# Four score maxima of the first batch set between the last projections, on a pair of PSUM banks that single-buffered value and gate columns leave free

## The chip, the cores and the metric

The kernel runs on one core of a Trainium2 chip. The metric is the device time of one execution in microseconds (us), as the median of several runs of the same program. Before the change that is 878.25 us (three runs, 877.59 to 878.86).

The engines are called as in the profile: PE is TensorE (PEld its weight loads), DVE is VectorE, ACT is ScalarE, POOL is GpSimd and SP is SyncE, which here issues nearly all DMAs of the stage in question. "L743" is line 743 of the kernel before.

## The reference

Two layers work on x of 16 batches x 256 tokens x 128 features, float32. Each layer normalises the rows, computes an attention `s` and a gated mixture of experts `g` from the same rows, and returns `x + s * silu(g)`. For the change only the first layer's attention matters, and within it what is done ahead of its softmax:

```python
xn = layernorm(x)
Q, K, V = (proj(W, b) for W, b in ((Wq, bq), (Wk, bk), (Wv, bv)))   # 16 heads of 8
scores = einsum('bhqd,bhkd->bhqk', Q, K) / sqrt(8) + rel_bias[:, clip(q - k)]
out = einsum('bhqk,bhkd->bhqd', softmax(scores), V) @ Wo.T + bo
```

The expert half of the layer needs, of the same normalised rows, the gate logits (8 columns) and the product with a shared matrix (128 columns).

## The kernel before, in words

Every engine has its own program, written by hand, and the programs meet in semaphores: `wait_ge` on one engine, `then_inc` on the other. An engine works strictly in the order of its program. The helper `staged` (line 113) writes a software pipeline: for i = 0, 1, 2, ... it calls each stage with batch i - lag, in the order in which the stages are listed.

**The projection stage** (`pre_pe`, `pre_act`, `pre_dve`) goes over the 16 batches of 256 tokens. For one batch b:

- PE transposes the rows (`transposes`, L729) and ACT copies them to SBUF (`transposed`, L1117).
- PE multiplies by the query and key weights into bank 6 or 7 (`project`, L736), and then by the value, gate and shared weights (264 columns, L743) into the pair of banks 2 and 3 for even batches, 4 and 5 for odd ones. `wide[1]` is the pair 2 and 3, `wide[2]` the pair 4 and 5, `wide[0]` the pair 0 and 1, of which the transposes use a part. Ahead of L743 stand three waits, for the copies that empty the pair: DVE's logits (`lg`) and values (`v`) and ACT's shared part (`sh`). The counters begin at 2, so `b + 1` means that batch b - 2 has been emptied.
- ACT scales queries and keys (`projected`, L1122 and L1123), waits until the DMA stores of batch b - 3 have left the ring of three buffers (`stored`), and copies the high bf16 pieces (L1132). Behind this it copies the shared part of batch b - 1 (`keep_shared`, L1136). For batch 15 the order is other: shared parts of 14 and 15 first, then the high pieces.
- DVE copies logits and values (`logits`, L1429, L1430) and then splits queries and keys into three bf16 pieces (`split`, L1419 to L1423). SP stores the pieces (`store_pieces`, L402, three DMAs a batch) and, between the stores of batches 8 to 12, loads the stacks of pieces for the first two batches of attention (`load_stacks`, four DMAs for each half of a batch).

**The maxima.** The attention works in eight steps t, each with two heads. Softmax needs the maximum of each score row first. `max_scores` (PE, L775 and L781) adds the bias and the products of a step into a pair of banks, 1024 columns, and `reduce_maxima` (DVE, L1646) reduces them to four columns. For batch 0 all eight steps stand between the projection stage and the attention; PE alternates between `wide[0]` and `wide[1]`, and waits from the third on for the reduction of the step before last. After t = 5 PE transposes the first four maxima (`transpose_maxima`, L794), ACT copies them (L1185), and SP places them as an additional row of the query stack (`place_maxima`, L420); this SP does only when the stores of all 16 batches have landed. `exp_scores` (L806), the first matmul of the attention proper, waits for that row. From batch 1 on, the maxima of a batch are made during the attention of the batch before.

```python
            pe.wait_ge(s_ba, 16)
            pe.wait_ge(a["init"], 3)
            for t in range(NPAIR):
                max_scores(0, 0, 0, t)
                if t == 5:
                    transpose_maxima(0, 0)
            attend(0, 0, 0, back=0)
```

After the attention come the experts of the first layer and the whole second layer; the change does not touch them.

Of the kernel before, what the change touches and what calls it, by code (L numbers as in the profile page):

```python
# [6 lines left out]
NB, S, D = 16, 256, 128  # L7
# [28 lines left out]
MID1 = 19  # L36
AHEAD = 3
TURN = {0: 0, 1: 1, 2: 2, 3: 3, 5: 4, 6: 5, 7: 6, 8: 7}
TD = ND * S // P
# [112 lines left out]
def build(nc, x, wpack, vectors, shb, relb, wcat0, wcat1, out):  # L152
# [10 lines left out]
    with ctx:  # L163
# [155 lines left out]
        block = ctx.enter_context(nc.Block())  # L319


        def turned_bank(b):
# [393 lines left out]
        def _(pe):  # L716
# [4 lines left out]
            def pre_pe():  # L721

                m = pre[0]

                def transposes(b, u, turn):
                    pe.wait_ge(m["xs"], b + 1)
                    pe.wait_ge(m["xT"], b + 1)
                    for j in range(2):
                        last = tr(bank[u][:, j * P:(j + 1) * P], one(xn_sb[0], b * 2 + j)[:, 0:D], ident[:, :])  # L729
                    last.then_inc(m["T"], 1)  # L730

                def project(b, u, turn):
                    pe.wait_ge(m["xT"], b + 3)
                    pe.wait_ge(m["qkf"], b + 1)
                    for i in range(2):
                        last = mm(bank[6 + u][:, i * S:(i + 1) * S], wqk_sb[:, i * D:(i + 1) * D], xT[u][:, :],  # L736
                                  start=True, stop=True)
                    last.then_inc(m["qkv"], 1)
                    pe.wait_ge(m["lg"], b + 1)
                    pe.wait_ge(m["v"], b + 1)  # L740
                    pe.wait_ge(m["sh"], b + 1)
                    for j in range(2):
                        last = mm(bank[2 + 2 * u + j][:, 0:VGS], xT[u][:, j * P:(j + 1) * P], vgs_sb, start=True, stop=True)  # L743
                    last.then_inc(m["gs"], 1)

                staged([(transposes, 1), (project, 2)])

# [6 lines left out]

            pre_pe()
            for name in ("xT", "qkf", "v", "lg", "sh"):
                pe.wait_ge(pre[0][name], NB + 2)


            a = A0  # L760
# [5 lines left out]

            def max_scores(n, u, turn, t):

                if t % 4 == 0:
                    pe.wait_ge(a[f"stk{u}{t // 4}"], turn * 64 + 64)  # L770
                if not isinstance(n, int) or n or t >= 2:
                    pe.wait_ge(a["Ared"], n * NPAIR + (t - 1))
                for e in range(2):
                    b_ = biasA[:, head(t, e), :]
                    mm(PA[t % 2][:, e * 2 * S:(e + 1) * 2 * S], turnb[:, :],  # L775
                       bass.AP(tensor=b_.tensor, offset=b_.offset, ap=[list(b_.ap)[0], [P, 2], [1, S]]),
                       start=True, stop=False)
                for c in range(2):
                    qt = 1 - c
                    for e in range(2):  # L780
                        last = mm(PA[t % 2][:, (2 * e + c) * S:(2 * e + c + 1) * S], qst[u][pair_rows(e, TROWS), place(t), qt * P:(qt + 1) * P],  # L781
                                  kst[u][pair_rows(e, TROWS), place(t), :], start=False, stop=c == 1)
                last.then_inc(a["A"], 1)
# [99 lines left out]

            pe.wait_ge(s_ba, 16)
            pe.wait_ge(a["init"], 3)
            for t in range(NPAIR):
                max_scores(0, 0, 0, t)
                if t == 5:
                    transpose_maxima(0, 0)
            attend(0, 0, 0, back=0)  # L890
# [205 lines left out]
        def _(act):  # L1096
# [14 lines left out]
            def pre_act():  # L1111
# [22 lines left out]
                def keep_shared(b, u, turn):  # L1134
                    act.wait_ge(m["v"], b + 3)
                    A(some(sh_sb, b * 2, 2), wide[1 + u][:, :].rearrange("p (j c) -> p j c", j=2)[:, :, D + E0:VGS], ACT.Copy  # L1136
                      ).then_inc(m["sh"], 1)
# [214 lines left out]
        def _(dve):  # L1352
# [40 lines left out]
            def finish_stats(done=None, lo=0, hi=T):  # L1393
# [12 lines left out]
                if done:  # L1406
                    dve.sem_inc(done, 1)

            def pre_dve(l, ne):
                m = pre[l]  # L1410
# [14 lines left out]
                def logits(b, u, turn):  # L1425
                    dve.wait_ge(m["gs"], b + 3)
                    dst = some(lg, b * 2, 2)[:, :, 0:ne]
                    vg = wide[1 + u][:, :].rearrange("p (j c) -> p j c", j=2)
                    V.tensor_copy(dst, vg[:, :, D:D + E0]).then_inc(m["lg"], 1)  # L1429
# [4 lines left out]

                staged([(logits, 3), (split, 3)])

# [204 lines left out]

            def reduce_maxima(n, t):
                dve.wait_ge(a["A"], n * NPAIR + (t + 1))
                if t % 4 == 0 and (not isinstance(n, int) or n):
                    dve.wait_ge(a["mT"], n * 2 + (t // 4 - 1))
                V.tensor_reduce(nmax[:, :, 2 * place(t):2 * place(t) + 2].rearrange("p c e -> p e c"),  # L1646
                                wide[t % 2][:, :].rearrange("p (e c k) -> p e c k", e=2, c=2),
                                AX.X, ALU.max, negate=True).then_inc(a["Ared"], 1)

            def add_bias(b, t):  # L1650
# [52 lines left out]

            for t in range(NPAIR):
                reduce_maxima(0, t)
# [327 lines left out]
```

## Time and profile before

| | |
|---|---|
| median of three runs | 878.25 us (877.59 to 878.86) |
| the profiled execution, its own time | 884.24 us |
| its span, first to last instruction | 882.2 us |
| mean granted clock of PE | 0.909 |
| busy share of PE, DVE, ACT, POOL | 83%, 65%, 55%, 52% |
| projection stage | until about 72.5 us |
| maxima of batch 0 | 70.5 to 83.4 us |

How to read it: the rows come from one profiled execution. A row of a timeline has the start, the time in us, engine, line, operation, the tiles written and read with their shape, and how many instructions the row joins; in brackets stands how long the engine had been idle before it and what ended that. A joined row's time runs from its first start to its last end. Instructions of ACT and DVE overlap a little at their ends, so that from start to start it is less than the time of one. The granted clock is 1.00 at 2.4 GHz and 0.50 at 1.2 GHz.

### The profile page before, as it was taken

To read this page: it belongs to the slowest core of one execution; us is meant where nothing else is said; L and a number is where in the kernel's file an instruction comes from. 1 tells how busy PE (TensorE), PEld (TensorE's weight loads), DVE (VectorE), ACT (ScalarE), POOL (GpSimd) and SP (SyncE) were. 2 spreads that over 40 slices of the span, in tenths; PEclk is the share of its full clock that TensorE was granted. 3 is DMA by queue.
4 is the path that set the end of the run, shared out by engine and by line. 5 is a ranking of instruction groups with operands and counts; after the bars stand their busy time and mean duration, and the time that the engine had idled before them with its cause. 6 is when DMAs were issued, how large, how long until landed. Compare 5 with 4: busy or idle time off the path is not lost. (4 is left out here: it accounts for less than half of the span.)

```text
span 882.2 us, 16891 instructions
## 1 busy us (share of the span) xinstructions
PE 730.6 (83%) x5338; PEld 493.3 (56%) x5338; DVE 569.6 (65%) x1292; ACT 486.1 (55%) x919; POOL 454.5 (52%) x398
## 2 busy tenths in 40 slices
PE   0977796879899999978999889899978667999880
PEld 0751131223233233337889778798867556999780
DVE  7768989778888788853433366756373655463344
ACT  0752574558787778775445538568720135455450
POOL 7911443458888888892544535400025653455451
PEclk9987797779999999979999999999975779999995
DMA  8994451012232222135788786540001321677956
GB/s 252 326 283 142 157 158 49 25 55 88 82 90 69 83 88 87 55 106 154 225 249 255 236 269 199 173 126 1 1 16 37 127 77 37 188 218 219 288 154 181
DMA packets 115377, 124.09 MB, mean 141 GB/s; under 512 B 10608, under 2 KB 97312, under 8 KB 115328
## 3 DMA queue, kind: packets, MB, share of 16 engines
q1 hardware_dynamic: 107200, 106.71, 40.5%
q0 software_dynamic: 8128, 16.78, 5.4%
q8 instruction: 24, 0.39, 0.2%
q14 instruction: 25, 0.20, 0.1%
HBM read 82.50 MB, written 40.81 MB: 140 GB/s over the span
## 5 line engine op out<-in xcount | busy, mean ns | idle before, releaser
L690 POOL DMA_INDIRECT yg_dram<-work x138 | 137.4, 996 | 164.5 <-DVE work L1753 133.5
L1263 ACT ACTIVATE work<-wide,work 128x256 f32<-128x256 f32 x324 | 130.1, 474 | 114.2 <-PE wide L902 111.6
L1646 DVE TENSOR_REDUCE work<-wide 128x4 bf16<-128x1024 f32 x128 | 156.8, 1226 | 35.0 <-PE wide L781 25.1
L913 PE MATMUL wide<-work 128*128 128x128 f32 x1296 | 158.7, 276 | 0.0
L913 PEld LDWEIGHTS wide<-work 128*128 128x128 f32 x1296 | 152.6, 193 | 0.8 <-ACT work L1263 0.3
L902 PE MATMUL wide<-xT,work 128*128 128x256 f32 x552 | 132.6, 383 | 11.0 <-issue 7.6
L654 POOL TENSOR_TENSOR work<-work,biasT 128x1024 f32<-128x1024 f32 x32 | 75.6, 2364 | 75.4 <-ACT work L1201 74.8
L902 PEld LDWEIGHTS wide<-xT,work 128*128 128x128 f32 x552 | 99.7, 191 | 25.7 <-issue 12.3
L654 POOL TENSOR_TENSOR yy<-yy,biasT 128x1024 f32<-128x1024 f32 x32 | 75.7, 2364 | 35.8 <-ACT yy L1201 35.3
L1208 ACT ACTIVATE yy<-yy 128x1024 f32<-128x1024 f32 x64 | 67.5, 1055 | 40.1 <-DVE yy L1655 38.6
L775 PE MATMUL wide<-biasA,turnb 128*128 128x512 bf16 x256 | 86.0, 421 | 3.2 <-ACT bufC L1136 2.9
L806 PE MATMUL wide<-work 49*128 49x256 bf16 x512 | 53.7, 290 | 42.1 <-DVE yy L1655 17.5
L1208 ACT ACTIVATE work<-work 128x1024 f32<-128x1024 f32 x64 | 67.3, 1052 | 17.0 <-DVE work L1655 17.0
L646 POOL DMA_INDIRECT xg_dram<-bufC,sloti x52 | 50.3, 968 | 38.1 <-issue 12.9
L646 POOL DMA_INDIRECT xg_dram<-bufB,sloti x64 | 63.0, 984 | 13.5 <-issue 12.8
L1725 DVE COPY xT<-wide 128x256 f32<-128x256 f32 x69 | 29.1, 422 | 56.5 <-PE wide L924 40.3
L806 PEld LDWEIGHTS wide<-work 49*128 49x128 bf16 x512 | 15.0, 96 | 89.8 <-issue 31.1
L1750 DVE TENSOR_TENSOR work<-wide,work 128x256 f32<-128x256 f32 x69 | 29.2, 423 | 40.2 <-PE wide L913 39.3
L781 PE MATMUL wide<-work 48*128 48x256 bf16 x512 | 54.4, 294 | 0.0
L781 PEld LDWEIGHTS wide<-work 48*128 48x128 bf16 x512 | 15.0, 96 | 62.5 <-issue 62.5
L1655 DVE TENSOR_TENSOR yy<-wide,biasT 128x1024 f32<-128x1024 f32 x32 | 39.1, 1221 | 9.8 <-PE wide L806 9.8
L823 PE MATMUL wide<-yy,work 128*25 128x256 f32 x512 | 43.1, 431 | 2.1 <-ACT yy L1208 1.7
(288 smaller groups left out, 1206.9 us busy)
## 6 DMA issues: line engine op xcount, KB each, us to landing
work<-in_wcat SPq DMA_DIRECT2D x73, 578.0 KB
work<-stk_dram SPq DMA_DIRECT2D x128, 96.0 KB
xg_dram<-empty SPq DMA_DIRECT2D x35, 260.0 KB, 2.6
work<-xg_dram SPq DMA_DIRECT2D x69, 130.0 KB
stk_dram<-yy SPq DMA_DIRECT2D x16, 384.0 KB, 3.0
stk_dram<-yy SPq DMA_DIRECT2D x16, 256.0 KB, 3.1
yy<-yg_dram SPq DMA_DIRECT2D x8, 512.0 KB, 6.4
biasT<-ext_dram SPq DMA_DIRECT2D x1, 3072.0 KB
```

What stands on the lines that cost most here:

```text
L646: g.indirect_dma_start(out=xg_dram[l], out_offset=bass.IndirectOffsetOnAxis(ap=sloti[k][:, t:t + 1].bitcast(u32), axis=0), in_=xn_sb[l][:, ...
L654: g.tensor_tensor(sc, sc, bass.AP(tensor=bt.tensor, offset=bt.offset + S - 1, ap=[list(bt.ap)[0], [4 * BW, 2], [P, 2], [-1, S]]), ALU.add) ...
L690: g.indirect_dma_start(out=yg_dram[l], out_offset=bass.IndirectOffsetOnAxis(ap=yid[v][:, s_:s_ + 1].bitcast(u32), axis=0), in_=yb[u][:, s_ ...
L775: mm(PA[t % 2][:, e * 2 * S:(e + 1) * 2 * S], turnb[:, :], bass.AP(tensor=b_.tensor, offset=b_.offset, ap=[list(b_.ap)[0], [P, 2], [1, S]] ...
L781: last = mm(PA[t % 2][:, (2 * e + c) * S:(2 * e + c + 1) * S], qst[u][pair_rows(e, TROWS), place(t), qt * P:(qt + 1) * P], kst[u][pair_row ...
L806: last = mm(PB[:, (2 * e + k) * S:(2 * e + k + 1) * S], kst[u][pair_rows(e), place(t), k * P:(k + 1) * P], qst[u][pair_rows(e), place(t), ...
L823: last = mm(PO[32 * i:32 * i + VCOLS, 0:S], vaug[u][:, k, h // 2, lo:lo + VCOLS], scores[t % NSC][:, at:at + S], start=(gr % 2 == 0 and k ...
L902: last = mm(HP[u][c // 2][:, (c % 2) * TS:(c % 2 + 1) * TS], wb[v][:, c * P:(c + 1) * P], rows, start=True, stop=True)
L913: last = mm(YP[u][:, s_ * D:(s_ + 1) * D], hb[u][:, c, s_ * P:(s_ + 1) * P], wb[v][:, HID + c * D:HID + (c + 1) * D], start=(c == 0), stop ...
L1208: A(scores[t], scores[t], ACT.Exp).then_inc(a["E"], 1)
L1263: A(hb[u][:, c, :], bank[2 + 2 * u + c // 2][:, (c % 2) * TS:(c % 2 + 1) * TS], ACT.Gelu, bias=wb[v][:, bc:bc + 1]).then_inc(m["gelu"], 1)
L1646: V.tensor_reduce(nmax[:, :, 2 * place(t):2 * place(t) + 2].rearrange("p c e -> p e c"), wide[t % 2][:, :].rearrange("p (e c k) -> p e c k ...
```

## The change

Batches 0 to 10 use the two pairs of banks for value, gate and shared columns in turn, as before. From batch 11 on (`LONE`) all use the pair 2 and 3, and the waits ahead of L743 ask for the batch just before. The pair 4 and 5 then takes the score tiles t = 0 to 3 of batch 0 (`EARLY` = 4), one after the other: a new stage `first_maxima` stands on PE behind the projection of batches 12, 13, 14 and 15, and on DVE behind their split. PE's matmuls of tile t wait for the reduction of tile t - 1, as there is one pair. Behind the projection stage PE first transposes the four maxima and then makes tiles 4 to 7 in the old pairs; DVE reduces these four. `reduce_maxima` moves up in the DVE program so that the new stage can call it.

```diff
--- before.py
+++ after.py
@@ -35,6 +35,8 @@
 GATED = ((0,), (1,), (2,), (3, 4))
 MID1 = 19
 AHEAD = 3
+LONE = 11
+EARLY = 4
 TURN = {0: 0, 1: 1, 2: 2, 3: 3, 5: 4, 6: 5, 7: 6, 8: 7}
 TD = ND * S // P
 NDJ = ND * E1
@@ -318,6 +320,9 @@
 
         block = ctx.enter_context(nc.Block())
 
+
+        def gated(b):
+            return wide[1 + b % 2 if b < LONE else 1]
 
         def turned_bank(b):
             return bank[b % 2 if b == 1 or b >= NB // 2 else 0]
@@ -736,14 +741,22 @@
                         last = mm(bank[6 + u][:, i * S:(i + 1) * S], wqk_sb[:, i * D:(i + 1) * D], xT[u][:, :],
                                   start=True, stop=True)
                     last.then_inc(m["qkv"], 1)
-                    pe.wait_ge(m["lg"], b + 1)
-                    pe.wait_ge(m["v"], b + 1)
-                    pe.wait_ge(m["sh"], b + 1)
+                    for name in ("lg", "v", "sh"):
+                        pe.wait_ge(m[name], b + (1 if b < LONE else 2))
                     for j in range(2):
-                        last = mm(bank[2 + 2 * u + j][:, 0:VGS], xT[u][:, j * P:(j + 1) * P], vgs_sb, start=True, stop=True)
+                        last = mm(gated(b)[:, j * 512:j * 512 + VGS], xT[u][:, j * P:(j + 1) * P], vgs_sb, start=True, stop=True)
                     last.then_inc(m["gs"], 1)
 
-                staged([(transposes, 1), (project, 2)])
+                def first_maxima(b, u, turn):
+                    t = b - (NB - EARLY)
+                    if t >= 0:
+                        if t == 0:
+                            pe.wait_ge(s_ba, 16)
+                        else:
+                            pe.wait_ge(A0["Ared"], t)
+                        max_scores(0, 0, 0, t, wide[2])
+
+                staged([(transposes, 1), (project, 2), (first_maxima, 2)])
 
             def route_pe(l, ne, prefix, total):
                 n, lo = (T - FIRST[l]) * ne, FIRST[l] * ne
@@ -752,11 +765,6 @@
                 mm(prefix[:, 0:n], below[:, :], rt[3][:, lo:lo + n], start=True, stop=True)
                 mm(total[:, 0:n], ones[:, :], rt[3][:, lo:lo + n], start=True, stop=True).then_inc(rou[l]["cum"], 1)
 
-            pre_pe()
-            for name in ("xT", "qkf", "v", "lg", "sh"):
-                pe.wait_ge(pre[0][name], NB + 2)
-
-
             a = A0
             PA, PB, PO, PX = wide[0:2], wide[2], bank[6], bank[7]
             PXh = PX.bitcast(bf16)
@@ -764,21 +772,22 @@
             def pair_rows(e, n=STK):
                 return slice(e * HALF, e * HALF + n)
 
-            def max_scores(n, u, turn, t):
-
+            def max_scores(n, u, turn, t, early=None):
+
+                into = early if early is not None else PA[t % 2]
                 if t % 4 == 0:
                     pe.wait_ge(a[f"stk{u}{t // 4}"], turn * 64 + 64)
-                if not isinstance(n, int) or n or t >= 2:
+                if early is None and (not isinstance(n, int) or n or t >= 2):
                     pe.wait_ge(a["Ared"], n * NPAIR + (t - 1))
                 for e in range(2):
                     b_ = biasA[:, head(t, e), :]
-                    mm(PA[t % 2][:, e * 2 * S:(e + 1) * 2 * S], turnb[:, :],
+                    mm(into[:, e * 2 * S:(e + 1) * 2 * S], turnb[:, :],
                        bass.AP(tensor=b_.tensor, offset=b_.offset, ap=[list(b_.ap)[0], [P, 2], [1, S]]),
                        start=True, stop=False)
                 for c in range(2):
                     qt = 1 - c
                     for e in range(2):
-                        last = mm(PA[t % 2][:, (2 * e + c) * S:(2 * e + c + 1) * S], qst[u][pair_rows(e, TROWS), place(t), qt * P:(qt + 1) * P],
+                        last = mm(into[:, (2 * e + c) * S:(2 * e + c + 1) * S], qst[u][pair_rows(e, TROWS), place(t), qt * P:(qt + 1) * P],
                                   kst[u][pair_rows(e, TROWS), place(t), :], start=False, stop=c == 1)
                 last.then_inc(a["A"], 1)
 
@@ -881,12 +890,13 @@
                         pe.wait_ge(a["onT"], 1)
                         route_pe(0, E0, PX[:, 0:T * E0], PX[:, T * E0:2 * T * E0])
 
-            pe.wait_ge(s_ba, 16)
+            pre_pe()
+            for name in ("xT", "qkf", "v", "lg", "sh"):
+                pe.wait_ge(pre[0][name], NB + 2)
             pe.wait_ge(a["init"], 3)
-            for t in range(NPAIR):
+            transpose_maxima(0, 0)
+            for t in range(EARLY, NPAIR):
                 max_scores(0, 0, 0, t)
-                if t == 5:
-                    transpose_maxima(0, 0)
             attend(0, 0, 0, back=0)
             attend(1, 1, 1, back=1)
             with pe.Fori(0, NB // 2 - 2) as it:
@@ -1133,7 +1143,7 @@
 
                 def keep_shared(b, u, turn):
                     act.wait_ge(m["v"], b + 3)
-                    A(some(sh_sb, b * 2, 2), wide[1 + u][:, :].rearrange("p (j c) -> p j c", j=2)[:, :, D + E0:VGS], ACT.Copy
+                    A(some(sh_sb, b * 2, 2), gated(b)[:, :].rearrange("p (j c) -> p j c", j=2)[:, :, D + E0:VGS], ACT.Copy
                       ).then_inc(m["sh"], 1)
 
                 def shared(b, u, turn):
@@ -1406,6 +1416,15 @@
                 if done:
                     dve.sem_inc(done, 1)
 
+            def reduce_maxima(n, t, early=None):
+                into = early if early is not None else wide[t % 2]
+                dve.wait_ge(A0["A"], n * NPAIR + (t + 1))
+                if t % 4 == 0 and (not isinstance(n, int) or n):
+                    dve.wait_ge(A0["mT"], n * 2 + (t // 4 - 1))
+                V.tensor_reduce(nmax[:, :, 2 * place(t):2 * place(t) + 2].rearrange("p c e -> p e c"),
+                                into[:, :].rearrange("p (e c k) -> p e c k", e=2, c=2),
+                                AX.X, ALU.max, negate=True).then_inc(A0["Ared"], 1)
+
             def pre_dve(l, ne):
                 m = pre[l]
 
@@ -1425,14 +1444,18 @@
                 def logits(b, u, turn):
                     dve.wait_ge(m["gs"], b + 3)
                     dst = some(lg, b * 2, 2)[:, :, 0:ne]
-                    vg = wide[1 + u][:, :].rearrange("p (j c) -> p j c", j=2)
+                    vg = gated(b)[:, :].rearrange("p (j c) -> p j c", j=2)
                     V.tensor_copy(dst, vg[:, :, D:D + E0]).then_inc(m["lg"], 1)
                     V.tensor_copy(some(vall, b * 2, 2), vg[:, :, 0:D]).then_inc(m["v"], 1)
                     if b == NB - 1:
                         dve.wait_ge(m["qkf"], NB + 2)
                         V.memset(bank[6][:, :], 0.0).then_inc(A0["init"], 1)
 
-                staged([(logits, 3), (split, 3)])
+                def first_maxima(b, u, turn):
+                    if b >= NB - EARLY:
+                        reduce_maxima(0, b - (NB - EARLY), wide[2])
+
+                staged([(logits, 3), (split, 3), (first_maxima, 3)])
 
             def router_logits(h):
                 lo, hi = h * T // 2, (h + 1) * T // 2
@@ -1638,14 +1661,6 @@
 
 
             a = A0
-
-            def reduce_maxima(n, t):
-                dve.wait_ge(a["A"], n * NPAIR + (t + 1))
-                if t % 4 == 0 and (not isinstance(n, int) or n):
-                    dve.wait_ge(a["mT"], n * 2 + (t // 4 - 1))
-                V.tensor_reduce(nmax[:, :, 2 * place(t):2 * place(t) + 2].rearrange("p c e -> p e c"),
-                                wide[t % 2][:, :].rearrange("p (e c k) -> p e c k", e=2, c=2),
-                                AX.X, ALU.max, negate=True).then_inc(a["Ared"], 1)
 
             def add_bias(b, t):
                 dve.wait_ge(a["B"], b * NPAIR + (t + 1))
@@ -1701,7 +1716,7 @@
                     elif t == 3 and back:
                         normalise_outputs(b - 1)
 
-            for t in range(NPAIR):
+            for t in range(EARLY, NPAIR):
                 reduce_maxima(0, t)
                 if t == 4:
                     route_shift(0)
```

## Rows read from the trace of the kernel before

**Rows 1.** Windows: stretch, busy us and count of each engine, granted clock, DMA share, GB/s
```profile
59.60:66.40 6.80, 5.34 (x12) 3.20 (x10) 3.10 (x9) 2.83 (x8) 0.00 (x0) 0.50 1.06 279
66.40:69.80 3.40, 1.13 (x4) 0.68 (x4) 2.46 (x6) 1.23 (x4) 0.00 (x0) 1.00 1.07 368
69.80:80.00 10.20, 9.38 (x38) 1.68 (x38) 8.29 (x10) 1.09 (x3) 0.00 (x0) 0.50 0.54 180
80.00:90.00 10.00, 7.03 (x55) 1.91 (x54) 8.77 (x8) 4.97 (x7) 3.51 (x2) 1.00 0.14 53
```

**Rows 2.** Timeline of ACT, 50 to 72 us
```profile
57.17 0.63 ACT L1132 ACTIVATE yy<-work 128x512 bf16<-128x512 f32 x1 [2.73 <-DMA stk_dram<-yy]
57.70 0.37 ACT L1136 ACTIVATE bufC<-wide 128x256 f32<-128x256 f32 x1
...
58.23 0.48 ACT L1122 ACTIVATE work<-wide,more 128x256 f32<-128x256 f32 x1
58.59 0.49 ACT L1123 ACTIVATE work<-wide,packed 128x256 f32<-128x256 f32 x1
...
69.40 0.66 ACT L1136 ACTIVATE bufC<-wide 128x256 f32<-128x256 f32 x2 [2.17 <-DMA stk_dram<-yy]
```

**Rows 3.** Timeline of DVE, 66 to 86 us
```profile
67.94 0.17 DVE L1429 COPY lg<-wide 128x16 f32<-128x16 f32 x1
68.03 0.41 DVE L1430 COPY yy<-wide 128x256 f32<-128x256 f32 x1
...
70.61 0.69 DVE L1419 TENSOR_TENSOR work<-work,yy 128x512 f32<-128x512 f32 x1 [1.58 <-ACT yy L1132]
...
71.79 0.69 DVE L1423 TENSOR_TENSOR yy<-work,yy 128x512 bf16<-128x512 f32 x1
...
79.90 3.49 DVE L1646 TENSOR_REDUCE work<-wide 128x4 bf16<-128x1024 f32 x3
```

**Rows 4.** Timeline of PE, 66 to 84 us
```profile
75.19 1.03 PE L775 MATMUL wide<-biasA,turnb 128*128 128x512 bf16 x2
76.16 0.61 PE L781 MATMUL wide<-work 48*128 48x256 bf16 x4
...
79.71 0.37 PE L794 MATMUL wide<-identb,work 128*8 128x128 bf16 x2
80.01 0.61 PE L775 MATMUL wide<-biasA,turnb 128*128 128x512 bf16 x2
80.56 0.39 PE L781 MATMUL wide<-work 48*128 48x256 bf16 x4
...
83.05 0.39 PE L806 MATMUL wide<-work 49*128 49x256 bf16 x4 [0.94 <-DMA work<-work]
```

**Rows 5.** Timeline of PE, 24 to 60 us (value and gate matmuls of batches 12 and 13)
```profile
53.58 1.13 PE L743 MATMUL wide<-packed,xT 128*128 128x264 f32 x4 [0.27 <-ACT bufC L1136]
54.54 0.38 PE L729 MATMUL wide<-ident,bufB 128*128 128x128 f32 x2
54.76 1.03 PE L736 MATMUL wide<-xT,packed 128*128 128x256 f32 x4
58.21 1.13 PE L743 MATMUL wide<-packed,xT 128*128 128x264 f32 x4 [2.42 <-ACT bufC L1136]
```

**Rows 6.** Timeline of PE, 55 to 72 us (batches 14 and 15)
```profile
62.54 2.10 PE L743 MATMUL wide<-packed,xT 128*128 128x264 f32 x4 [1.41 <-ACT bufC L1136]
64.43 1.91 PE L736 MATMUL wide<-xT,packed 128*128 128x256 f32 x4
66.53 1.13 PE L743 MATMUL wide<-packed,xT 128*128 128x264 f32 x4 [0.18 <-ACT bufC L1136]
```

**Rows 7.** The stores of pieces, 28 to 80 us: issue times in ns, landing
```profile
L402 SPq DMA_DIRECT2D stk_dram<-yy x48: 372/493/1577, 28.6 to 73.4; - x48
...
DMA to landing us min/median/max: 2.5/3.1/4.6
```

**Rows 8.** Timeline of SP's queue, 0 to 95 us: placing of the maxima
```profile
80.58 7.07 SPq L420 DMA_DIRECT2D work<-work  x4
```

## The prediction

> **What bounds the kernel now.** I read the busy time and granted clock of the stretch round the change first, then the order of ScalarE (ACT), of TensorE (PE) and of VectorE (DVE) there, and last the first wait of the attention stage. The change touches 50 to 84 us only; everything later waits for what this stretch hands over.
>
> From 56 to 72 us no engine is full: in [rows 1] the DMA share is above 1 up to 69.8 us while PE, DVE and ACT are each idle for a good part. In [rows 2] ACT's copy of the high pieces of batch 12 (57.17, line 1132) had waited 2.73 us for the stores of batch 9, which free its ring buffer. Three batches later the two copies of the shared part (69.40) stand behind the same kind of wait, now for the stores of batch 12. From 57.17 to 69.40 that is 12.23 us for three batches, 4.08 us each (the copies for batches 13 and 14, at 61.49 and 65.48, wait in the same way). So the last projections go at the pace of the stores, and PE and DVE have holes; into these the change puts the four maxima.
>
> From 72.4 us on it is otherwise: the last pieces end at 72.48 (71.79 + 0.69), and then DVE reduces eight score tiles one after the other until 83.39 [rows 3]. The attention of batch 0 begins at 83.05, when its first matmul is released by the DMA that places the first four maxima [rows 4]. From the last pieces to there: 10.57 us. This is the stretch from which the four are taken.
>
> **What the change takes away.** Four of the eight maxima leave the stretch after 72.48. At the lower of PE's two clock levels one costs PE 0.97 + 0.61 = 1.58 us (75.19 to 76.16, and its end); at the higher level 0.55 + 0.39 = 0.94 (80.01 to 80.56) [rows 4]. DVE needs 3.49 / 3 = 1.16 us for one reduction [rows 3]. So four are worth 4.6 to 6.3 us here. No DMA is added or removed; the queue of SyncE keeps its order: stack loads, stores, then the placing of the maxima.
>
> **What it adds.** The early maxima write to the pair of banks 4 and 5, and the value and gate columns of batches 11 to 15 have the pair 2 and 3 alone. So PE's value and gate matmuls of batch b (line 743) must now wait until the copies out of batch b-1 are done, where they waited for b-2. The last of these copies is ACT's shared part (line 1136). On ACT it stands behind the projections and the high pieces of batch b itself, that is, behind a result of PE's matmuls just ahead. Behind the waiting matmul on PE are queued the maximum, the transposes of the next batch but one, and the query and key matmuls of the next batch, on which ACT waits. That closes a circle in every batch:
>
> Shared copy 0.37 (57.70); PE starts 0.14 later (58.07 to 58.21); value and gate matmuls 0.96 (53.58 to 54.54); the transposes 0.22 (54.54 to 54.76); the maximum 0.94; query and key matmuls 1.03 (54.76); ACT's two projections 0.36 + 0.49 = 0.85 (58.23, 58.59); the high pieces to the next shared copy 0.53 (57.17 to 57.70). Sum 5.04 us, from [rows 2, 4, 5], against 4.08 now. PE idles 1.9 us of each such turn, in one piece. DVE does its 0.50 of logits and values (67.94 to 68.44), its 1.87 of splitting (70.61 to 72.48) and one reduction beside it: 3.5 us [rows 3], hidden by the circle. The wait of the first maximum for the stacks costs nothing as I read it: they are issued ahead of the stores of batch 9 on the same queue, those let ACT go at 57.17, and PE comes to the maximum at 59.3. If a load came late, PE would stand by that much: some 1.5 us, were it as far behind as the longest store landing of [rows 7] is behind the median (4.6 and 3.1); I take none.
>
> With the higher clock throughout, the chain is: the shared copy of batch 11 stays at 57.70, so the value and gate matmuls at 58.21 are now those of batch 12, where they were those of batch 13. (Those of batch 11 go to 53.58, where batch 12 stood; that delay ends in ACT's wait for the stores up to 57.17.) Shared copies of 12 at 62.74, of 13 at 67.78. The next turn has no transposes (0.22 less) and at the end no high pieces (0.53 less): copy of 14 at 72.07. Then 0.37 + 0.14 to the value and gate matmuls of 15 at 72.6 (now 66.53 [rows 6]), 1.13 for them, 0.50 logits and values, 0.37 shared copy, 0.63 high pieces, 1.87 splitting: last pieces at 77.1, which is 4.6 us later than now.
>
> From there two ways lead to the first attention matmul. By the maxima: fourth reduction 1.2, the transposes, behind which PE holds the fifth maximum, 0.3 (79.71 to 80.01), fifth maximum 0.94, two reductions 2.3 (and the router's small one between them), the eighth maximum 0.94: 82.8, some tenths more with the router's [rows 3, 4]. By the stores: three issues of 0.49, the last landing 2.5 to 3.1 us after its issue [rows 7], so the rows may be placed at 80.6 to 81.2, and 2.47 us from that issue to PE's start (80.58 to 83.05) [rows 4, 8]: 83.1 to 83.7. I take 83.5 against 83.05 now: **+0.5 us**. The four maxima saved and the longer circle are nearly equal, if the clock holds.
>
> **The clock.** It hardly can. Now it is at 0.50 (the lower level) from 59.6 to 66.4 and from 69.8 to 80.0 [rows 1]. It fell after PE had idled 2.42 us to 58.21 [rows 5], and again after the idle time that begins at 67.7, when PE had ended batch 15 [rows 6]; it rose at 66.4 after a stretch without a gap over 0.2 us that begins at 62.54 [rows 6]. In the first fall nothing changes: the same idle time ends at 58.21. And each turn then has 1.9 us without matmul. At present a fall is hidden under the stores; in the circle each PE step lies on the path. At the lower level a turn is 0.37 + 0.14 + 1.89 (62.54 to 64.43) + 0.44 (transposes, twice 0.22, an estimate) + 1.58 + 1.91 + 0.85 + 0.53 = 7.71 us [rows 2, 4, 6]. If the level were low from 59.6 to the end, the shared copies of 12, 13, 14 would come at 64.5 (its value and gate matmuls still run at the higher level), 72.2 and 78.9, the last pieces at 84.9, the fifth maximum would end at 88.0 and three more 1.58 apart: first attention matmul 92.7, **+9.7 us**. PE would then work 5.8 us on end in each turn, as it did before the rise at 66.4, so part of the time comes back at the higher level. The idle time of a turn, 1.9 us, lies between the 0.94 before 83.05 [rows 4], in a stretch that kept the higher level, and the 2.42 before 58.21, after which it was lost; the two rows are about as far from it, so I take the middle of +0.5 and +9.7: **+5.1 us**.
>
> The Trainium skill, "TensorE: Matmul & The Clock Gate" ("A second HAM failure mode: psum-queue depth-cycling"), tells of a kernel whose PE idles briefly between groups while it goes round PSUM banks, so that the clock swings between its levels. By that rule the whole change would cost near +5; without it, +0.5. The rows show both behaviours, as said above, and no run here yet shows this turn.
>
> What follows 83 us is the same program from the same hand-over: each wait there is for an earlier step, so I carry the shift to the end one to one. The profiled execution took 884.24 us with a span of 882.2, 6.0 above the median 878.25; I take the difference of the spans and add it to the median: 878.25 + 5.1 = 883.3 us.
>
> **Rivals.** First, the clock holds: +0.5, or +2.0 with a late stack load, so most likely no change to be seen: 878.8 us. For it: 80 to 90 us in [rows 1]. Against it: the fall that comes from the idle time before 58.21, which the change leaves.
>
> Second, faster: the stores set the pace after all. Were the stores to land more than 5.0 us apart, ACT would stand for them in both kernels, the circle would fit beneath, and the last pieces would stay near 72.5. The attention would then begin 6.4 us (83.5 less 77.1) after that, or up to 8 with the maxima at the lower level (four times 0.64 more, in part under the placing), where it takes 10.57 now; with 7.1, the middle: 878.25 - 3.5 = 874.8 us. It decides at 5.0 us per batch; 4.08 is measured, and with batches further apart the stores have less to wait for, not more. The DMA share above 1 speaks for it, the 0.96 us missing against it. The same page of the Trainium skill ("HAM oscillation — how this bites in real kernels") reports a matmul kernel in which double buffering in PSUM gave no further gain; by that, a single pair here would be free and this rival right. The trace speaks against it: even with two pairs, PE's wait of 2.42 us ended with ACT's shared copy [rows 5].
>
> Third, the lower clock holds nearly all through: up to 878.25 + 9.7 = 887.9 us. For it: it was low for 17.0 of the 20.4 us before 80.0 [rows 1].
>
> **How the numbers follow.** About 0.2% (1.8 us) is what a measurement of this kernel can tell from no change. Forecast and third rival together 0.70 (0.45 for +1.8 to +7, 0.25 for more), the clock that holds 0.20, the faster rival 0.10. So faster 0.10, same 0.20, slower 0.70. The range leaves out the faster rival and the topmost tenth: 877.5 to 888.0. It takes in both bounds, +0.5 and +9.7, and the stack load's 1.5 on the lower one.
>
> **What would show it.** Right: PE's line 743 for batches 12 to 15 each idle some 2 us, ended by ACT's line 1136, and not by DVE; shared copies 5 to 8 us apart; ACT's line 1132 no longer waits for the stores; last pieces at 77 to 85 us; only four reductions after them; first attention matmul at 83.5 to 92; granted clock at 0.5 in part of 59.6 to 85. Wrong: shared copies still 4.1 us apart, or the last pieces before 75 us; or a matmul of line 775 that waits for a stack load; or the attention starts later and the end does not, which would mean that something later takes the shift up.

## The result and the profile after

The changed kernel is slower: 884.85 us median of 19 runs against 877.92 of the kernel before, ratio 1.0085 with a 95% interval of 1.0063 to 1.0107, that is 5.5 to 9.4 us. Forecast were +5.1 us and a range up to +9.7.

In the lines after, L1142, L1146, L747, L784, L790, L803, L815, L407 and L425 are the old L1132, L1136, L743, L775, L781, L794, L806, L402 and L420. The timeline of ACT, to be read beside [rows 2]; the row at 58.69 is the high pieces of batch 12, the others are the shared copies of batches 10 to 14:

```profile
53.32 0.37 ACT L1146 ACTIVATE bufC<-wide 128x256 f32<-128x256 f32 x1
...
58.69 0.63 ACT L1142 ACTIVATE yy<-work 128x512 bf16<-128x512 f32 x1
59.23 0.37 ACT L1146 ACTIVATE bufC<-wide 128x256 f32<-128x256 f32 x1
...
65.94 0.37 ACT L1146 ACTIVATE bufC<-wide 128x256 f32<-128x256 f32 x1
...
72.65 0.37 ACT L1146 ACTIVATE bufC<-wide 128x256 f32<-128x256 f32 x1
...
78.40 0.38 ACT L1146 ACTIVATE bufC<-wide 128x256 f32<-128x256 f32 x1
```

From copy to copy it is 5.91, 6.71, 6.71 and 5.75 us, where the kernel before had about 4.1. None of the high pieces of batches 12 to 15 waits for a store any more (the bracket is missing at 58.69). PE, beside [rows 4 to 6]:

```profile
53.83 2.00 PE L747 MATMUL wide<-packed,xT 128*128 128x264 f32 x4 [2.51 <-ACT bufC L1146]
...
59.74 1.13 PE L747 MATMUL wide<-packed,xT 128*128 128x264 f32 x4 [2.01 <-ACT bufC L1146]
60.70 1.00 PE L784 MATMUL wide<-biasA,turnb 128*128 128x512 bf16 x2
...
66.45 1.13 PE L747 MATMUL wide<-packed,xT 128*128 128x264 f32 x4 [2.01 <-ACT bufC L1146]
...
73.16 1.13 PE L747 MATMUL wide<-packed,xT 128*128 128x264 f32 x4 [2.02 <-ACT bufC L1146]
...
78.93 2.10 PE L747 MATMUL wide<-packed,xT 128*128 128x264 f32 x4 [1.49 <-ACT bufC L1146]
...
85.70 0.37 PE L803 MATMUL wide<-identb,work 128*8 128x128 bf16 x2 [3.28 <-DVE work L1424]
...
91.53 0.39 PE L790 MATMUL wide<-work 48*128 48x256 bf16 x4
92.48 0.39 PE L815 MATMUL wide<-work 49*128 49x256 bf16 x4 [0.55 <-DMA work<-work]
```

In every turn PE stands 2.0 us (1.5 for batch 15), and ACT's shared copy ends it. The first early tile (60.70) follows its value and gate matmuls at once, so no stack load is late. The attention begins at 92.48 instead of 83.05. The end of the stage, DVE beside [rows 3] and SP beside [rows 8]:

```profile
83.72 0.69 DVE L1442 TENSOR_TENSOR yy<-work,yy 128x512 bf16<-128x512 f32 x1
84.33 1.23 DVE L1424 TENSOR_REDUCE work<-wide 128x4 bf16<-128x1024 f32 x1
87.69 1.23 DVE L1424 TENSOR_REDUCE work<-wide 128x4 bf16<-128x1024 f32 x1 [2.14 <-PE wide L790]
```

```profile
64.62 21.31 SPq L407 DMA_DIRECT2D stk_dram<-yy  x12
90.01 6.45 SPq L425 DMA_DIRECT2D work<-work  x3
```

The last pieces end at 84.41, 11.9 us later than before. DVE then has the fourth reduction and stands 2.14 us, as PE makes the fifth tile only behind the transposes of the first four maxima. SP places the maxima at 90.01, 5.60 us after the last pieces: the stores of batch 15 must have landed. PE ends its eighth tile at 91.92 and stands 0.55 us more for the placed row, so the two ways to the attention end close together. Last, the granted clock, beside [rows 1]:

```profile
50.00:55.00 5.00, 2.49 (x11) 1.79 (x9) 2.90 (x7) 3.01 (x8) 0.00 (x0) 0.89 1.03 267
55.00:60.00 5.00, 2.99 (x9) 2.04 (x9) 2.22 (x5) 2.12 (x5) 0.00 (x0) 0.77 1.10 315
...
65.00:70.00 5.00, 3.55 (x14) 2.15 (x15) 2.32 (x6) 1.59 (x4) 0.00 (x0) 0.76 0.76 199
...
75.00:80.00 5.00, 3.52 (x11) 2.07 (x8) 2.69 (x4) 1.22 (x3) 0.00 (x0) 0.50 0.47 157
```

The level swings between 60 and 75 us and is low from 75 to 90. The DMA share, above 1 before, falls below 0.8 from 65 us on: the stores no longer set the pace.

The span of this profiled execution is 879.3 us, less than the 882.2 before, although the attention begins 9.4 us later. Span less start of the attention is 799.1 us before and 786.8 after, and between 788 and 805 in the twelve profiles below, though the program from there on is the same. So a single span cannot judge a change of this size; the stage is read from the profiles and the time from the repeated runs.

### The profile page after: what moved, and what is told of

It reads as the page before. It is cut to its first block and busy times, and to the rows that moved or that the text cites. A ratio compares the mean times of both kernels' runs of the same rounds, so it can differ in the third digit from the quotient of the medians.

```text
span 879.3 us, 16891 instructions
## 1 busy us (share of the span) xinstructions
PE 728.8 (83%) x5338; PEld 492.2 (56%) x5338; DVE 568.1 (65%) x1292; ACT 486.6 (55%) x919; POOL 453.0 (52%) x398
## 5 line engine op out<-in xcount | busy, mean ns | idle before, releaser
L695 POOL DMA_INDIRECT yg_dram<-work x138 | 135.6, 983 | 160.9 <-DVE work L1768 126.1
L815 PE MATMUL wide<-work 49*128 49x256 bf16 x512 | 53.5, 290 | 40.6 <-DVE yy L1670 15.9
L784 PE MATMUL wide<-biasA,turnb 128*128 128x512 bf16 x256 | 85.6, 419 | 0.0
L815 PEld LDWEIGHTS wide<-work 49*128 49x128 bf16 x512 | 15.0, 96 | 86.8 <-issue 35.5
L790 PE MATMUL wide<-work 48*128 48x256 bf16 x512 | 54.2, 293 | 0.0
L790 PEld LDWEIGHTS wide<-work 48*128 48x128 bf16 x512 | 15.0, 96 | 62.2 <-issue 62.2
L1743 DVE TENSOR_TENSOR work<-work,spare 128x2 int32<-128x2 f32 x69 | 12.7, 185 | 53.7 <-DMA yg_dram<-work 47.3
```

What stands on the lines that cost most here:

```text
L695: g.indirect_dma_start(out=yg_dram[l], out_offset=bass.IndirectOffsetOnAxis(ap=yid[v][:, s_:s_ + 1].bitcast(u32), axis=0), in_=yb[u][:, s_ ...
L784: mm(into[:, e * 2 * S:(e + 1) * 2 * S], turnb[:, :], bass.AP(tensor=b_.tensor, offset=b_.offset, ap=[list(b_.ap)[0], [P, 2], [1, S]]), st ...
L790: last = mm(into[:, (2 * e + c) * S:(2 * e + c + 1) * S], qst[u][pair_rows(e, TROWS), place(t), qt * P:(qt + 1) * P], kst[u][pair_rows(e, ...
L815: last = mm(PB[:, (2 * e + k) * S:(2 * e + k + 1) * S], kst[u][pair_rows(e), place(t), k * P:(k + 1) * P], qst[u][pair_rows(e), place(t), ...
```

## The experiments

| run | ratio to the kernel before, 95% interval | attention begins, us |
|---|---|---|
| before | 1 | 83.1 |
| the change | 1.0085 (1.0063 to 1.0107) | 92.5 |
| e9, the change again | 1.0135 (1.0090 to 1.0181) | 91.1 |
| e1, shared copy first | 0.9989 (0.9960 to 1.0019) | 80.6 |
| e2, before with shared copy first | 1.0007 (0.9976 to 1.0037) | 82.0 |
| e3, single pair, no early maxima | 1.0083 (1.0044 to 1.0123) | 91.7 |
| e7, two early maxima | 1.0060 (1.0031 to 1.0088) | 86.4 |
| e4, idle times filled, all | 1.0094 (1.0066 to 1.0123) | 85.8 |
| e5 and e10, filled but for the tail | 1.0048 (1.0018 to 1.0078), 1.0038 (1.0003 to 1.0073) | 86.2, 85.4 |
| e6, before, filled | 0.9994 (0.9970 to 1.0018) | 83.6 |
| e11, only the tail filled | 1.0165 (1.0125 to 1.0205) | 92.1 |
| e12, e1 and later transposes | 0.9990 (0.9963 to 1.0018) | 80.3 |
| e8, e12 and maxima ahead of the stores' wait | 0.9948 (0.9923 to 0.9972) | 78.5 |

The runs e1 to e4, e5 to e8 and e9 to e12 were made together, each group on one chip.

**Is it the circle through ACT's order?** In e1 ACT copies the shared part of batch b-1 ahead of the projections of batch b; the early maxima and the single pair stay.

```diff
-                    if b == NB - 1:
-                        keep_shared(b - 1, 1 - u, 0)
-                        keep_shared(b, u, 0)
...
-                staged([(transposed, 1), (projected, 2), (shared, 3)])
+                staged([(transposed, 1), (shared, 3), (projected, 2)])
```

> ACT copies the shared part of batch b-1 ahead of the projections and high pieces of batch b, all else as in the changed kernel. Theory (the circle through ACT's order makes the turns long): the copy then waits only for DVE's values, the turns fall back to the stores' pace of about 4.1 us, the last pieces come at 73 to 75 us, the first attention matmul at 79 to 82, and the time is 1 to 4 us below the kernel before. Rival (one pair of banks, or the maxima's own work on PE and DVE, is too dear in itself, whatever ACT's order): turns of 6 us or more stay, first attention matmul after 88, time 5 us or more above the kernel before.

The high pieces on ACT in e1:

```profile
57.97 0.63 ACT L1139 ACTIVATE yy<-work 128x512 bf16<-128x512 f32 x1 [2.33 <-DMA stk_dram<-yy]
...
62.47 0.63 ACT L1139 ACTIVATE yy<-work 128x512 bf16<-128x512 f32 x1 [2.60 <-DMA stk_dram<-yy]
...
66.38 0.63 ACT L1139 ACTIVATE yy<-work 128x512 bf16<-128x512 f32 x1 [0.26 <-DMA stk_dram<-yy]
...
70.17 0.63 ACT L1139 ACTIVATE yy<-work 128x512 bf16<-128x512 f32 x1 [1.10 <-DMA stk_dram<-yy]
```

They wait for the stores again and follow at 4.5, 3.9 and 3.8 us; the last pieces end at 72.8 and the attention begins at 80.6, all as the theory had it. The cost of the change is gone, by a move on ACT alone. The gain over the kernel before that was expected, 1 to 4 us, does not show in the time: the interval holds 1. The same order in the kernel before (e2) does nothing that shows in the time, so it is the circle that it cures.

> The same new order of ACT in the kernel before, with two pairs and no early maxima. Theory (the stores set the pace there): no change, within 1.5 us of the kernel before, first attention matmul at 82 to 84. Rival (ACT's order alone is worth something): over 2 us faster.

**Is it the pair or the early maxima?** e3 keeps the single pair and puts all eight maxima behind the projections again; e7 is half of the change. In both the transposes of the maxima stand behind the sixth tile, as before.

```diff
-EARLY = 4
+EARLY = 0
...
-            transpose_maxima(0, 0)
+            pe.wait_ge(s_ba, 16)
             for t in range(EARLY, NPAIR):
                 max_scores(0, 0, 0, t)
+                if t == 5:
+                    transpose_maxima(0, 0)
```

> Value and gate columns on one pair from batch 11 on as in the changed kernel, but all eight maxima behind the projections as before. Theory: the circle stands without the maximum, 4.1 us at the higher clock and 6.1 at the lower, the tail of eight reductions is whole: last pieces at 74 to 80, first attention matmul at 85 to 91, time 2 to 8 us above the kernel before. Rival (the maxima between the projections are what costs, not the pair): no change against the kernel before.

Shared copies of batches 11 to 13 in e3:

```profile
59.44 0.37 ACT L1148 ACTIVATE bufC<-wide 128x256 f32<-128x256 f32 x1
...
65.69 0.37 ACT L1148 ACTIVATE bufC<-wide 128x256 f32<-128x256 f32 x1
...
71.32 0.37 ACT L1148 ACTIVATE bufC<-wide 128x256 f32<-128x256 f32 x1
```

Turns of 6.25 and 5.63 us without any maximum in them: the pair alone costs about as much as the whole change (1.0083 against 1.0085; the intervals are some 0.4 and 0.2% to either side). The rival falls; last pieces (82.0) and attention (91.7) come even a little later than expected. In the change the way from the last pieces to the attention is shorter than in e3 (8.1 us against 9.7), but its turns are longer, and the two come out even.

```diff
-LONE = 11
-EARLY = 4
+LONE = 13
+EARLY = 2
...
```

> Half of the change: only two maxima early, value and gate columns on one pair from batch 13 on, transposes of the maxima behind the sixth tile as before. Theory (every batch on one pair adds one long turn): shared copies 6 to 6.7 us apart for two turns instead of three, last pieces at 77 to 81, first attention matmul at 85 to 89, time 2 to 6 us above the kernel before. Rival (the cost is in the early maxima's tail, with the transposes ahead of the fifth tile): no more than 1 us above.

In e7 the shared copies of batches 12 to 14 are 6.25 and 4.41 us apart and the attention begins at 86.4, 3.3 us late; the time is 2.7 to 7.7 us above. As expected; the 6 to 6.7 held for one of the two turns only.

**How much is the clock?** Unused matmuls keep PE busy while it waits. Six of 512 columns stand ahead of each waiting L747 of batches 11 to 14, into the bank of the next query and key product, which overwrites them; in e4 eight more stand ahead of the transposes of the maxima.

```diff
+                    if b >= LONE and b < NB - 1:
+                        pe.wait_ge(m["qkf"], b + 2)
+                        fill(bank[7 - u], 6)
                     for name in ("lg", "v", "sh"):
...
             pe.wait_ge(a["init"], 3)
+            fill(bank[0], 8)
             transpose_maxima(0, 0)
```

> The changed kernel with matmuls whose results nothing uses in PE's idle times: six 512-column ones ahead of each waiting value and gate matmul of batches 11 to 14, eight ahead of the transposes of the maxima. Theory (half of the cost is PE's lower clock level after the idle times): granted clock above 0.9 from 56 to 80 us, turns of 5 to 5.6 us, last pieces at 77 to 80, first attention matmul at 84 to 87, time 1 to 4 us above the kernel before. Rival (the length of the circle at any clock): clock up, but turns stay at 6.6 us and the time 6 to 8 us above.

In e4 the level was 1.00 from 50 to 80 us, the turns took 5.13 us and the last pieces ended at 77.9: the stage did what the theory said. The time did not: at 1.0094 it is 5.8 to 10.8 us above the kernel before, where 1 to 4 were expected. e5 and e10 leave the eight out, e11 has these alone, e6 has the six in the kernel before, and e9 is the change beside e10 and e11 on one chip.

> As the run with filled idle times, but without the eight matmuls ahead of the transposes of the maxima; 24 unused matmuls are left. Theory (the clock lengthens the turns): turns of 5.1 us and last pieces at 77 to 79 as there, first attention matmul at 85 to 88, held by the landing of the last stores, time 2 to 5 us above the kernel before. Rival (filling costs as much later as it saves here): first attention matmul as early, but time 7 us or more above.

> The same 24 unused matmuls in the kernel before, ahead of its value and gate matmuls of batches 11 to 14. Control for the filling itself. Theory: the stores set the pace there, last pieces at 72 to 73, first attention matmul at 82 to 83.5, time within 1.5 us of the kernel before. Rival (filling costs something later, whatever the stage does): 3 us or more above with an unchanged stage.

> The changed kernel once more, as the measure for the next two on the same chip. Theory: shared copies 6 to 6.8 us apart, last pieces at 82 to 85, first attention matmul at 90 to 93, 5 to 9 us above the kernel before.

> The 24 unused matmuls ahead of the waiting value and gate matmuls, beside the changed kernel on one chip. Theory (PE's lower level after its idle times is part of the cost): first attention matmul 4 to 7 us ahead of the changed kernel's, time 2 to 5 us below it, and still 2 to 5 above the kernel before. Rival (the clock in this stage does not reach the end): time within 1 us of the changed kernel.

> Only the eight unused matmuls ahead of the transposes of the maxima, in the changed kernel. Theory (they were not needed: the landing of the last stores holds the attention): first attention matmul within 1 us of the changed kernel's, time within 1.5 us of it. Rival (they cost something, which would say why the run with both sorts gained nothing): 2 us or more above the changed kernel.

Shared copies of batches 11 to 14 in e9, and then in e10:

```profile
59.17 0.37 ACT L1146 ACTIVATE bufC<-wide 128x256 f32<-128x256 f32 x1
...
67.00 0.37 ACT L1146 ACTIVATE bufC<-wide 128x256 f32<-128x256 f32 x1
...
72.14 0.37 ACT L1146 ACTIVATE bufC<-wide 128x256 f32<-128x256 f32 x1
...
78.16 0.39 ACT L1146 ACTIVATE bufC<-wide 128x256 f32<-128x256 f32 x1
```

```profile
57.67 0.37 ACT L1154 ACTIVATE bufC<-wide 128x256 f32<-128x256 f32 x1
...
62.81 0.37 ACT L1154 ACTIVATE bufC<-wide 128x256 f32<-128x256 f32 x1
...
67.94 0.37 ACT L1154 ACTIVATE bufC<-wide 128x256 f32<-128x256 f32 x1
...
72.35 0.39 ACT L1154 ACTIVATE bufC<-wide 128x256 f32<-128x256 f32 x1
```

Windows of e10 (columns as in [rows 1]):

```profile
55.00:60.00 5.00, 4.11 (x23) 2.13 (x21) 2.83 (x8) 2.13 (x5) 0.00 (x0) 1.00 1.02 297
60.00:65.00 5.00, 4.28 (x24) 2.42 (x22) 3.23 (x7) 2.13 (x5) 0.00 (x0) 1.00 1.02 280
65.00:70.00 5.00, 4.28 (x24) 2.37 (x22) 3.23 (x6) 2.13 (x5) 0.00 (x0) 1.00 1.01 312
```

e5 came as expected: turns of 5.13 us, the attention at 86.2, the time 1.6 to 6.8 us above the kernel before. e9 shows both lengths in one kernel: 7.83 us for a turn at the lower level and 5.14 for the next at the higher. In e10 the level holds, and each full turn has 5.13 or 5.14. Beside e9 on one chip e10 begins the attention 5.7 us sooner and is 7.2 us faster (879.57 against 886.82, medians; 4 runs of e9, 12 of e10), more than the 2 to 5 expected, and still above the 876.2 of the kernel before. That is 7.2 of 10.6 us, and 5.7 of 8.1 at the start of the attention. The share is not sharp: from the ratios of e5 and e10 against those of the change and of e9 it comes out between two fifths and three quarters. So a large part of the cost is PE's lower level in the circle, and the rest its length. The filling itself costs nothing that shows where it is off the path (e6).

The eight matmuls in the tail are another matter. e11 begins the attention 1.0 us later than e9, but its last pieces are later by as much: from these on both need 7.94 us, so at the hand-over the eight change nothing, as the theory had it. The time is nearer the rival: the median is 2.6 us above that of e9, and all six runs of e11 (from 887.79) lie above the four of e9 (up to 887.74), though the intervals of the ratios (1.0165 and 1.0135) overlap. e4 against e5 leans the same way. So they seem to cost something behind the hand-over; where, no run shows. The level does not tell it: from 85 to 95 us it is 0.50 in the profile of e4, but also in that of e5.

**What holds the attention at the end?** e12 lets PE make the fifth and sixth tile ahead of the transposes, on top of e1. e8 also lets SP place the maxima before it waits for the last stores.

```diff
-            transpose_maxima(0, 0)
             for t in range(EARLY, NPAIR):
                 max_scores(0, 0, 0, t)
+                if t == 5:
+                    transpose_maxima(0, 0)
```

```diff
+            sp.wait_ge(s_fill, 3)
+            place_maxima(0, 0, 0)
             for u in range(NRING):
                 sp.wait_ge(pre[0][f"stored{u}"], len(range(u, NB, NRING)) * STORES * 16)
-            sp.wait_ge(s_fill, 3)
-            place_maxima(0, 0, 0)
```

> Shared copy first, and PE makes the fifth and sixth tile ahead of the transposes; SyncE still waits for the last stores ahead of placing the maxima. Theory (the landing of the last stores then holds the attention alone): first attention matmul at 80 to 81, no sooner than with the shared copy first alone, time 0 to 2 us below the kernel before. Rival (the order on PE was what the best version gained by): first attention matmul at 78 to 79, time 3 us or more below.

> Early maxima with ACT's shared copy first, and two more steps: PE makes the fifth and sixth tile ahead of the transposes, and SyncE places the first maxima ahead of its wait for the last stores. Theory (behind the last pieces two ways compete, the maxima's and the stores'): last pieces at 72 to 74 as with the shared copy first alone, first attention matmul at 78 to 80 instead of 80.6, time 3 to 5 us below the kernel before. Rival (only one of the two ways matters, or the attention takes the gain back): first attention matmul at 80 to 81, time within 2 us of the kernel before.

PE at the hand-over, first in e12, then in e8:

```profile
80.29 0.39 PE L815 MATMUL wide<-work 49*128 49x256 bf16 x4 [1.35 <-DMA work<-work]
```

```profile
78.48 0.39 PE L815 MATMUL wide<-work 49*128 49x256 bf16 x4 [0.49 <-DMA work<-work]
```

In e12 PE has its tiles done and stands 1.35 us for the placed row; the start is hardly sooner than in e1. With the placing ahead, it begins at 78.5, 6.0 us behind the last pieces against 6.8 in e12; the other 1.0 us is last pieces that ended sooner (72.5 against 73.5). e8 is 2.5 to 6.8 us faster than the kernel before, and so beats both kernels. Against e12 the gain is not shown apart in the time: the two intervals overlap. The placing needs no store; the wait guards score tiles that the steps from the fifth on write, and by the program these still wait for the second placing behind it.

## Why the prediction was right, and where it missed

**Right.** The direction and the mechanism: the value and gate matmuls wait for the shared copy in each turn (2.0 us; forecast 1.9), stores and stack loads no longer matter, and the early tiles bring nothing while the turns are long. e1 shows the circle by cutting it. The two ends of the bound were right to about a tenth: 5.04 and 7.71 us a turn, measured 5.14 and 7.83 in e9. e10, where the level held at 1.00, follows the chain of the higher level almost as it was added up: shared copies of batches 11 to 14 at 57.67, 62.81, 67.94 and 72.35 (forecast 57.70, 62.74, 67.78 and 72.07), last pieces at 77.4 (77.1). In the change the level swings between the bounds, as taken.

**In part luck: the +5.1.** Where between +0.5 and +9.7 the time would fall was not worked out: it is the middle. The reason given, that the idle time of 1.9 us is about as far from 0.94 as from 2.42, is a misreading (0.96 and 0.52). The stretch "on end" before the rise at 66.4, to which the 5.8 us of a turn were likened, was 3.8 us. The attention began 9.4 us later (e9: 8.1), not 5.1, and +5.1 lies below the interval of the time; the range holds it. Of the 4.3 us between 9.4 and 5.1, 1.5 are batch 11 and 1.0 the tail (both below); the rest, some 1.9, goes with the level, which was low for more than half of the time from 60 us to the last pieces.

**Missed: batch 11.** Of the later matmuls of batch 11 it said that "that delay ends in ACT's wait for the stores up to 57.17". It did not. They came at 53.83 as forecast, but after 2.51 us of idle time, and they ran at the lower level already (2.00 us). The high pieces of batch 12 came at 58.69 without any wait, 1.5 us later, and the whole chain with them. I had let the clock fall one batch too late. In e10, where it does not fall, the copy behind those high pieces comes at 57.67, as forecast.

**Missed: the tail.** From the last pieces to the attention it is 8.1 us, where the sum had 6.4 at the higher level, 7.8 at the lower and 7.1 in the middle. Two things stand behind it. First, the level was 0.50 from 85 to 90 us, so the way by the maxima alone took 7.5 us (84.41 to 91.92) instead of 5.7; e10, with a high level in the turns, has 0.55 from 80 to 85 and the same 7.5. Second, I priced the way by the stores at 3.5 to 4.1 us from the last pieces to the placing; it took 5.60 in the profile after, 5.30 in e1 and 5.55 in e10. The very last store landed 4.6 us after its issue, against 2.7 in the kernel before, though the DMA share was 0.02 or less from 88 us on. What lay in its way shows in the DMA views of the profile after, from 85.3 to 90.1 us (first line) and from 87.9 to 89.3 us:

```profile
stk_dram<-yy SPq DMA_DIRECT2D x1, 128.0 KB, 4.6
...
q8 instruction: 1, 0.02, 4.3%
q1 hardware_dynamic: 8, 0.00, 2.0%
```

At 88.00 a load of 16 KB of instructions (q8) takes 0.97 us, and six packets of the store (q1) start only as it ends. Of the 48 completions that the three stores of batch 15 report, 47 were in at 88.11 and the last at 90.00. It is the same in seven of the fourteen traces (the change, e1, e4, e5, e9, e10, e11): the last packets follow such a load, and the last completion comes 1.4 to 1.9 us after the one ahead of it. In the other seven the load comes behind the last packet or was over 2.7 us or more before the last completion, which then follows within 0.34 us. No run moves the load by itself. In the change it could cost at most the 0.55 us by which the placed row came later than the eighth tile.

**One to one to the end** is borne out only roughly. In time the change has +5.5 to +9.4 us, for shifts of the attention's start of 9.4 and 8.1. The shifts of e3, e10, e1 and e8 (+8.7, +2.4, -2.4, -4.6) lie within the intervals of their times; the times of e4 and e11 lie above their shifts (+2.8 and +9.1) by 3.0 us and 1.9 us at the least.

**The rivals.** That the clock holds: not in the changed kernel. That the stores set the pace: not in the change, but it is what e1 makes true; the gain forecast for it, 3.5 us, is smaller there (2.4 at the start of the attention). PE's wait of 2.42 us, brought against this rival, was no evidence: the shared copy that ended it stood behind high pieces which had themselves waited for stores, up to 57.17. The level low throughout: no, it swung.

**The clock and the second pair.** In e9 a turn at the lower level took 7.83 us and the next one, at the higher, 5.14. The Trainium skill, "TensorE: Matmul & The Clock Gate", tells of such a swinging clock in "A second HAM failure mode: psum-queue depth-cycling"; this trace agrees. With ACT's order as it is, the second pair is worth 0.83% here (e3); with the other order, single pair and early maxima together cost nothing that shows (e1), and no run has the single pair alone in that order. The same page of the Trainium skill ("HAM oscillation — how this bites in real kernels") reports a kernel in which double buffering in PSUM gave no further gain; that holds for the kernel measured there, and e3 shows otherwise here.

## What to carry to other kernels

Before a double buffer is given up, look at what stands ahead of the copy that empties it on the copying engine: if that is work which needs the waiting engine's next product, the two close a circle, and each turn takes the sum of all steps on it (here 5.1 to 7.8 us instead of 4.1). The cure may be to copy first, as in e1. In such a circle TensorE's idle time can be paid twice: here the clock fell, and a turn at the lower level took 7.83 us instead of 5.14.

## What was not expected of the hardware

The granted clock fell again and again in turns with an idle time of 2.0 to 2.5 us (0.50 from 75 to 90 us), and 24 unused matmuls in these held it at 1.00, so that the attention began 5.7 us sooner. The same program from the start of the attention to the end took between 787 and 805 us in fourteen profiled executions. And a store of 128 KB, with the DMA engines otherwise nearly done, landed 4.6 us after its issue instead of 2.7, where a load of instructions of 0.97 us stood ahead of its last packets.
